# Parts of a layer's later stages made in earlier ones, two heads' keys loaded during the recurrence, and halved padding writes

## The edit

The loads of the first two heads' keys move from the attention block to just before the last group of keys of the recurrence, into a buffer that held the parts of `x`; the query of the last step moves to the attention's units, which now make 19; one of the last two stores of keys is issued from the scalar engine. In the attention the values of the third and fourth batch are made within the first unit, the keep-busy matmuls there fall away, and the exponential's table is asked for earlier. In the conditioned attention the padding of `q_rows` and `k_rows` is written in halves, the first one after the first two normalised tiles, the padding of `v` later, and the first two tiles are halved earlier. Weight chunk 0 of the feed-forward, and the router's logits, the shared gate and the two parts of `yT` for the first three batches, are made within the conditioned attention. The feed-forward makes the rest, computes the gate by a tanh in place of a sigmoid, and spreads the router's chain over its first three units. Its core:

```diff
+def load_keys(sp, kh, k_kept, k_in, h):
+    sp.dma_start(kh[:, h % 2, :, 0:H1 - 1, :], k_kept[h][:, :, 0:H1 - 1, :]).then_inc(k_in[h % 2], 16)
...
-        x_part = sb("x_part", [P, 2, J, B, T], FP16)
+        x_part = kh[:].rearrange("p e q h n -> p (e q h n)").rearrange("p (w j b t) -> p w j b t", w=2, j=J, b=B)
...
-            return (h, c) if h >= 0 else None
+            return (h, c) if h >= 0 and t < T - 1 else None
...
-                first = n * KSET % H1
+                if n == (T - QB) // KSET - 1:
+                    sp.wait_ge(k_out[0], 16 * (T - QB) // KSET)
+                    sp.wait_ge(r_psum, T - QB + 1)
+                    for h in range(2):
+                        load_keys(sp, kh, k_kept, k_in, h)
                 sp.wait_ge(k_lo, (n + 1) * KSET)
-                for q in range(2):
-                    sp.dma_start(k_kept[first:first + KSET, :, q, n * KSET // H1, :].rearrange("h p n -> p h n"),
-                                 k_made[:, n % 2, q]).then_inc(k_out[n % 2], 16)
+                keep(sp, n, 0)
+                if n < (T - QB) // KSET - 1:
+                    keep(sp, n, 1)
...
-            keep_busy(pe, R[0][:], w_one[:, 0, 0:P], w_two[:, 0, 0:HALF], 4)
+            keep_busy(pe, R[0][:], w_one[:, 0, 0:P], w_two[:, 0, 0:HALF], 3)
...
+            act.wait_ge(k_lo, T - QB)
+            keep(act, (T - QB) // KSET - 1, 1)
...
-        left = [(H1 - 2, c) for c in range(H1 - LATE, H1)] + [(H1 - 1, c) for c in range(H1)]
+        left = [(H1 - 2, c) for c in range(H1 - LATE - 1, H1)] + [(H1 - 1, c) for c in range(H1)]
...
-            sp.wait_ge(k_out[0], 16 * (T - QB) // KSET)
-            load_keys(0)
-            load_keys(1)
...
             first_group(0)
-            keep_busy(pe, S[0][:], w_part("v", 0, 0)[:, 0:P], w_part("v", 0, 0)[:, 0:HALF], 4)
             pe.wait_ge(k_ready, 1)
             pe.wait_ge(k_in[0], 16)
             scores(0)
             first_group(1)
-            first_group(2)
-            first_group(3)
...
                     else:
-                        pe.wait_ge(v_ready, B)
+                        first_group(2)
                     pe.wait_ge(p_ready, u + 1)
                     turned(u)
+                    if u == 0:
+                        first_group(3)
...
-                if u == 1:
+                if u == 2:
                     pe.wait_ge(bo_ready, 1)
+                    pe.wait_ge(v_ready, B)
...
             key_hi(0, first_keys)
+            nc.scalar.activation(root[:], ones[0:1, 0:1], ACT.Exp)
             first_value_hi(0)
             exps(0)
             first_value_hi(1)
-            first_value_hi(2)
-            first_value_hi(3)
...
+                if u == 0:
+                    first_value_hi(2)
...
+                if u == 0:
+                    first_value_hi(3)
...
-            at = n % (3 if t < TILES else 4 if t < TILES + 2 else 5)
+            at = n % (3 if t < TILES else 4 if t < TILES + 2 or t >= AHEAD else 5)
...
+            def ahead_of_ffn(b):
+                pe.wait_ge(turn_read, turn_of["y", b] + 1)
+                if b:
+                    pe.wait_ge(ffn["lg_read"], b)
+                else:
+                    kind, n = last[4]
+                    pe.wait_ge(mx_done if kind == "score" else exp_done, n + 1)
+                    pe.wait_ge(ffn["w_in"], 48)
+                for j in range(J):
+                    pe.matmul(bk[4][:, 0:T], ffn["gv"][:, j, :], yT[:, j, batch_cols(b)],
+                              start=(j == 0), stop=(j == J - 1))
+                for tc in range(TC):
+                    for j in range(J):
+                        mm = pe.matmul(bk[4][:, T + tc * E:T + (tc + 1) * E], yT[:, j, tile_cols(b * TC + tc)],
+                                       ffn["gw"][:, j, :], start=(j == 0), stop=(j == J - 1))
+                mm.then_inc(y_in, 1)
...
+                if t >= AHEAD and (t - AHEAD) % 2 == 0 and (t - AHEAD) // 2 < B - 1:
+                    ahead_of_ffn((t - AHEAD) // 2)
...
+                if t == TILES - 1:
+                    nc.scalar.activation(rms[0:1, 0:1], ident[0:1, 0:1], ACT.Exp)
...
+                b = (t - AHEAD - 1) // 2
+                if (t - AHEAD) % 2 == 1 and 0 <= b < B - 1:
+                    act.wait_ge(y_in, b + 1)
+                    nc.scalar.activation(ffn["gate"][:, batch_cols(b)], bk[4][:, 0:T], ACT.Tanh, scale=0.5)
+                    nc.scalar.activation(ffn["lg"][:, b * TC:(b + 1) * TC, :].rearrange("p i e -> p (i e)"),
+                                         bk[4][:, T:T + TC * E], ACT.Copy).then_inc(ffn["lg_read"], 1)
...
-                if b >= TC:
-                    halved(b - TC)
+                if b < TC:
+                    halved(b)
...
-            nc.gpsimd.memset(q_rows[:, :, :, 3 * SLOT:], 0.0).then_inc(pads, 1)
+            pool.wait_ge(xn_ready, TC)
+            nc.gpsimd.memset(q_rows[:, 0:TILES // 2, :, 3 * SLOT:], 0.0).then_inc(pads, 1)
             rest(0)
             rest(1)
-            nc.gpsimd.memset(k_rows[:, :, :, 3 * SLOT:], UNIT).then_inc(pads, 1)
-            nc.gpsimd.memset(v[:, :, :, DH2:], 1.0).then_inc(pads, 1)
+            nc.gpsimd.memset(k_rows[:, 0:TILES // 2, :, 3 * SLOT:], UNIT).then_inc(pads, 1)
+            nc.gpsimd.memset(q_rows[:, TILES // 2:, :, 3 * SLOT:], 0.0).then_inc(pads, 1)
+            nc.gpsimd.memset(k_rows[:, TILES // 2:, :, 3 * SLOT:], UNIT).then_inc(pads, 1)
...
+            nc.gpsimd.memset(v[:, :, :, DH2:], 1.0).then_inc(pads, 1)
+            pool.wait_ge(k_lo, TILES)
+            pool.wait_ge(xt_psum, TILES)
+            pool.wait_ge(ffn["wf_in0"], 16)
+            temp = qk[:].rearrange("p a n -> p (a n)")
+            split_chunk(nc, pool, ffn, 0, temp[:, 0:6 * P], y_temp, 0)
...
+            for b in range(B - 1):
+                cols = batch_cols(b)
+                raw = temp[:, 0:J * T].rearrange("p (j t) -> p j t", j=J)
+                pool.wait_ge(turn_read, turn_of["y", b] + 1)
+                if b:
+                    pool.wait_ge(ffn["y_ready"], 2 * b)
+                nc.gpsimd.tensor_scalar(x_hi[:, :, cols], yT[:, :, cols], YS, 0.0, ALU.mult, ALU.add)
+                nc.gpsimd.tensor_scalar(raw, yT[:, :, cols], YS, 0.0, ALU.mult, ALU.add).then_inc(y_temp, 1)
+                pool.wait_ge(y_temp, 3 + b)
+                nc.gpsimd.tensor_tensor(x_lo[:, :, cols], raw, x_hi[:, :, cols],
+                                        ALU.subtract).then_inc(ffn["y_ready"], 1)
+                pool.wait_ge(ffn["lg_read"], b + 1)
+                nc.gpsimd.tensor_scalar(ffn["gate"][:, cols], ffn["gate"][:, cols], 0.5, 0.5,
+                                        ALU.mult, ALU.add).then_inc(ffn["y_ready"], 1)
...
+def split_chunk(nc, pool, a, c, big, written, made):
+    par = c % 2
+    for n, (cols, ready) in enumerate(((slice(0, 4 * P), a["gu_ready"]), (slice(4 * P, 6 * P), a["d_ready"]))):
+        if "free" in a and c >= 2:
+            pool.wait_ge(a["free"][n], 2 * (c - 2) + 2)
+        nc.gpsimd.tensor_scalar(a["w_hi"][:, par, cols], a["wf"][:, par, cols], WFS, 0.0, ALU.mult, ALU.add)
+        nc.gpsimd.tensor_scalar(big[:, cols], a["wf"][:, par, cols], WFS, 0.0,
+                                ALU.mult, ALU.add).then_inc(written, 1)
+        pool.wait_ge(written, made + n + 1)
+        nc.gpsimd.tensor_tensor(a["w_lo"][:, par, cols], big[:, cols], a["w_hi"][:, par, cols],
+                                ALU.subtract).then_inc(ready, 1)
...
-    CW_AT = 3
+    CW_AT = 4
...
-            for i in range(TILES):
+            for i in range(TILES - TC, TILES):
                 for j in range(J):
                     mm = pe.matmul(LB[:, i * E:(i + 1) * E], yT[:, j, i * P:(i + 1) * P], gw[:, j, :],
                                    start=(j == 0), stop=(j == J - 1))
             mm.then_inc(lg_psum, 1)
-            for hf in range(2):
-                for j in range(J):
-                    mm = pe.matmul((MB, UB)[hf][:], gv[:, j, :], yT[:, j, halves[hf]],
-                                   start=(j == 0), stop=(j == J - 1))
-                mm.then_inc(gate_psum, 1)
+            for j in range(J):
+                mm = pe.matmul(MB[:, 0:T], gv[:, j, :], yT[:, j, last], start=(j == 0), stop=(j == J - 1))
+            mm.then_inc(gate_psum, 1)
...
-            for hf in range(2):
-                nc.scalar.activation(y_hi[:, :, halves[hf]], yT[:, :, halves[hf]], ACT.Copy,
-                                     scale=YS).then_inc(y_hi_ready, 1)
+            nc.scalar.activation(y_hi[:, :, last], yT[:, :, last], ACT.Copy,
+                                 scale=YS).then_inc(y_hi_ready, 1)
+            act.wait_ge(gate_psum, 1)
+            nc.scalar.activation(gate[:, last], MB[:, 0:T], ACT.Tanh, scale=0.5).then_inc(gate_ready, 1)
             act.wait_ge(chain, 3)
             nc.scalar.activation(ex[:].rearrange("p i e -> p (i e)"),
                                  ex[:].rearrange("p i e -> p (i e)"), ACT.Exp).then_inc(exps, 1)
-            for hf in range(2):
```

(58 more changed lines are left out.)

124 lines of the change are left out of this document (57 added, 67 removed).

## The computation

```python
B, T, D = 4, 256, 256
# 1 GRU over T steps, then attention on its states (16 heads of 128)
x = x + attn(gru(cond_2048, x))                     # causal softmax attention, out @ Wo + bo
# 2 conditioned attention without a mask (16 heads of 16)
xn = rms_norm(x, g_norm) * (1.0 + scale) + shift    # scale, shift = cond @ W_emb + b_emb
q, k, v = split(xn @ W_qkv); q, k = rms_norm(q, g_q), rms_norm(k, g_k)
o = softmax(q @ k.T * 16 ** -0.5) @ v
y = o + o @ W_out
# 3 routed feed-forward on y: 16 experts of 176, top 4, and a shared one of 704
w, idx = top_k(softmax(y @ gate_w.T), 4)            # weights of a row sum to 1
shared = silu_mul(y @ shared_gate_up.T) @ shared_down.T * sigmoid(y @ shared_gate_vec.T)
x = x + shared + sum_over_experts(silu_mul(y @ gate_up[e].T) @ down[e].T * w[e])
```

## The kernel as it stood

| what | value |
|---|---|
| time, median of 3 runs | 1015.22 us (1012.39 to 1018.44) |
| the profiled execution's own time | 1017.57 us |
| its span in the profile | 1015.7 us |
| busy: PE, PEld, DVE, ACT, POOL | 94%, 75%, 68%, 58%, 57% |
| first matmul of the attention block | 458.89 us |
| first instruction of the conditioned attention | 660.94 us |
| first matmul of the feed-forward block | 777.60 us |

### One profiled run, no edit

The page is one execution under the profiler, slowest core; times in us unless marked ns, Lnnn a source line. Parts: engine busy times, 40 slices in busy tenths (PEclk is TensorE's granted clock), DMA queues, the critical chain, the costliest instruction groups (busy, mean ns, idle before and its releaser), DMA issues. The chain is left out here.

```text
span 1015.7 us, 37730 instructions
## 1 busy us (share of the span) xinstructions
PE 951.5 (94%) x15031; PEld 760.6 (75%) x15031; DVE 694.0 (68%) x2755; ACT 593.7 (58%) x2044; POOL 574.4 (57%) x1260
## 2 busy tenths in 40 slices
PE   3899999999999999998999999778888999999997
PEld 3799999999999999986888888545445565666664
DVE  5887777777777777775766667758863566656665
ACT  4666666666666666666777777657783433333332
POOL 2677766666666666665777765277003365556552
PEclk8555555555555555559999999999996999999999
DMA  9110111111111111113222231010000144334331
GB/s 366 46 23 15 25 24 25 25 24 17 22 25 25 25 25 24 18 21 101 71 72 72 88 130 40 1 41 1 2 2 16 32 127 125 116 109 125 127 112 42
DMA packets 79802, 58.99 MB, mean 58 GB/s; under 512 B 64886, under 2 KB 70776, under 8 KB 79116
## 3 DMA queue, kind: packets, MB, share of 16 engines
q1 hardware_dynamic: 79628, 56.58, 19.5%
HBM read 47.33 MB, written 8.98 MB: 55 GB/s over the span
## 5 line engine op out<-in xcount | busy, mean ns | idle before, releaser
L558 POOL COPY gp<-hq 128x16 f16<-128x16 f16 x256 | 68.2, 266 | 151.2 <-DVE hq L522 151.1
L598 POOL TENSOR_TENSOR q_part<-q_raw,q_part 128x64 f16<-128x64 f32 x238 | 113.6, 477 | 19.3
L335 PE MATMUL gq<-gp,wq_part 128*128 128x64 f16 x1428 | 121.1, 242 | 0.0
L1962 POOL TENSOR_SCALAR w_hi<-wf_ffn 128x512 f16<-128x512 f32 (+1 forms) x56 | 29.7, 530 | 158.5 <-POOLq L1182 69.6
L263 PE MATMUL gr<-hq,w_one 128*128 128x4 f16 x2048 | 118.0, 166 | 0.0
L319 PE MATMUL gq<-gp,raws 128*128 128x64 f16 x1440 | 115.3, 236 | 0.0
L596 POOL CAST q_part<-q_raw 128x64 f16<-128x64 f32 x238 | 111.8, 470 | 0.4
L1888 ACT ACTIVATE h_hi<-hT 128x512 f16<-128x512 f32 x56 | 35.3, 630 | 130.0 <-DVE hT L1940 130.0
L373 ACT ACTIVATE r_scan<-gr 128x8 f32<-128x8 f32 x256 | 46.3, 181 | 110.7 <-PE gr L263 110.6
L335 PEld LDWEIGHTS gq<-gp,wq_part 128*128 128x128 f16 x1428 | 94.9, 132 | 0.0
L263 PEld LDWEIGHTS gr<-hq,w_one 128*128 128x128 f16 x2048 | 94.1, 104 | 0.0
(11 more groups left out here) (271 smaller groups left out, 2955.8 us busy)
## 6 DMA issues: line engine op xcount, KB each, us to landing
wf_ffn<-in_wf SPq DMA_DIRECT2D x28, 384.0 KB, 3.1
k_kept<-k_made SPq DMA_DIRECT2D x60, 128.0 KB, 2.8
kh<-k_kept SPq DMA_DIRECT2D x16, 480.0 KB, 3.6
raw_attn<-in_pairs SPq DMA_DIRECT2D x8, 770.0 KB, 4.4
cw_of<-cw_rows SPq DMA_DIRECT2D x9, 512.0 KB, 3.4
shared<-in_wq SPq DMA_DIRECT2D x1, 2056.0 KB, 11.0
q_part<-in_wk SPq DMA_DIRECT2D x1, 2048.0 KB, 15.0
cw_of<-cw_rows SPq DMA_DIRECT2D x4, 448.0 KB, 3.6
```

The lines of the kernel that those rows point to most:

```text
L335: mm = pe.matmul(q_bank[t % 2][:, 0:B * QB].rearrange("p (b t) -> p b t", b=B), wq_part[:, w, c, j * P:(j + 1) * P], gp[:, g, j, :, h * QB ...
L558: nc.gpsimd.tensor_copy(gp[:, :, :, :, t].rearrange("p q j b -> p q (j b)"), hq[:, nxt, :, 2::3]).then_inc(h_stored, 1)
L598: nc.gpsimd.tensor_tensor(q_part[:, 1, h, :, :, c], src, q_part[:, 0, h, :, :, c], ALU.subtract).then_inc(q_split, 1)
```

## A guess before measuring

The prediction took the tensor engine, busy for 94% of the span, as the bound, with gains only at three block starts. Its terms, -3 - 1.5 - 9 + 3 + 3.5 + 0.5 = -6.5 us, gave about 1008.5 us, between 1003 and 1014.5.

## Timing with the edit

The kernel now needs 0.59% less time.

The changed kernel took 1008.58 us (median of six executions beside six of the kernel before, which took 1014.95 us in them): a ratio of 0.9941, 95% interval 0.9915 to 0.9967, or about 6.0 us less. 1008.5 us was forecast. Five of the six executions took 1006.98 to 1013.16 us (median 1007.44), and the sixth, a slow one of 4083.33 us, is left out of the ratio. The medians alone differ by 6.4 us with it and by 7.5 us without it.

The account below looks back on a forecast made before the run.

Parts of the forecast that it names:

- First product 9 us earlier: Feed-forward's start: with only a quarter of the logits and gate left there, its first product comes 9 us earlier.
- Moved work, 3.5 us given back in the conditioned attention: Conditioned attention: three quarters of logits and gate run there beside engines busy for 80 to 90%; 3.5 us charged.
- Low clock 3 us: Feed-forward's start: if the clock rises no sooner, products run at half speed for some 5 us; 2.5 to 3 lost.
- router's chain 0.5 us: Feed-forward: the router's chain, placed between the first units, may cost 0.5 us.
- Attention's start 3 us earlier: Attention's start: keys loaded, one query less and two groups of values behind them bring the units about 3 us earlier.
- Conditioned attention's start 1.5 us earlier: Conditioned attention's start: padding written after the first two normalised tiles and in halves frees about 1.5 us.
- The named way to a loss: Conditioned attention: added work stalls in-order queues 8 us or more, low clock met again at feed-forward's start; 1017 us; slower 0.09.

## Afterwards

### Why the prediction was right in its total, though not in its terms

The kernel became 6.0 us faster (ratio 0.9941, interval 0.9915 to 0.9967; medians 1014.95 and 1008.58 us), and 1008.5 us had been forecast. The largest cause is that work of the feed-forward's start is made inside the conditioned attention: three quarters of the router's logits and of the shared gate, and, by the GpSimd engine, weight chunk 0 and three quarters of the parts of `yT`. The feed-forward's first product starts 4.56 us after the last sum of `yT` and not 13.28. With all these pieces put back, and the rest of the change left in, the kernel took 1012.53 us (ratio 0.9978, 0.9964 to 0.9991): they are worth 3.7 of the 6.0 us. With the logits and gate alone ahead, and the GpSimd's pieces back in the feed-forward, the first product came at the same 4.56 us, so the logits and gate alone move it; the kernel took 1010.84 us (ratio 0.9958, 0.9946 to 0.9970), 2.0 of the 3.7 us. The attention's new start is worth most of the rest, 1.6 us by the profiles.

The forecast was a sum of six terms, and here is each, by stretches of the profiles before and after, counted from the end of the recurrence.

- **First product 9 us earlier.** It came 8.7 us earlier. One batch's gate and logits take 2.05 and 1.86 us at the half clock that holds there, so a quarter of both stays in the way, as forecast.
- **Moved work, 3.5 us given back in the conditioned attention.** From its start to the last sum of `yT`, without the last product, it grew from 111.84 to 114.38 us; with the 0.1 us gained at its start (below), the moved work costs 2.6 us. A batch's gate and logits hold the tensor engine there for 1.76 us (761.52 to 763.28), three of them for 5.3 us; by that difference about half of it fell into time in which the engine waited. It comes with the logits and gate: with chunk 0 and the parts made in the feed-forward the stretch is 114.19 us, as long.
- **Low clock 3 us, router's chain 0.5 us.** These terms were put too high. From the first product to the end the time grew by 1.9 us (225.83 to 227.71), not 3.5, and the two costs overlap instead of adding up. By the first product of the down projection 1.6 us had been lost (5.76 us after the first product before, 7.37 after): the clock was at 0.50 in 780 to 785 us, the first 24 products took 6.91 us, and the vector engine stood idle for 1.50 us ahead of its first `prod` (788.00), so that the chain was hidden. In the two kernels whose clock was full from the first product on (with keep-busy matmuls, and with the attention's old start) the way to the down projection took 6.91 us, as now the chain was in the way of `prod`. To the end they took 227.3 and 227.2 us, only 0.4 to 0.5 us less than at half clock. And the low stretch had begun some 5 us later than before (0.63 in 770 to 775 us before, 0.65 in 775 to 780 after, both times behind the last steps in which the tensor engine waits for the vector engine), so that the last product of the conditioned attention took 3.15 us, not 3.78: 0.6 us back. In all clock and chain cost 1.3 us.
- **Attention's start 3 us earlier.** This term was mis-sized. The first unit's transposes did come 3.0 us earlier, counted from the recurrence's end (11.60 to 8.62 us). But the block ended only 1.4 us earlier (203.66 to 202.26). The prediction had said itself that the moved values are still paid inside the units, some 1.3 us a group, and then put the unpaid 3 us into the sum. By the fourth unit 1.7 us were left (20.38 to 18.64 us). With the old start put back the kernel took 1011.35 us (ratio 0.9964, 0.9949 to 0.9979), by times 2.3 us of gain for the new start; the profiles, five with it and two without, say 1.6 us.
- **Conditioned attention's start 1.5 us earlier.** This term is absent. It was read off one pair of instructions, and that pair did get quicker (2.18 to 0.61 us). The first product there came 2.0 us earlier after the block's start (5.49 to 3.53 us). But the halves of the padding did not vanish: three memsets of 0.96 us now stand in a row beside the third pair of normalised tiles, which took 3.72 us. The sum of squares behind it on the vector engine waited, the scalar engine waited for that sum ahead of its next copy of `v`, the tensor engine idled for 2.79 us until that copy, and the first transposes of `q_rows` came at 13.20 us, against 13.30. Both starts had some 3 us of half clock in them; in the two profiles without any there, the transposes came at 12.33 us with the padding's old order and at 13.07 with the new. With the old order the kernel took 1008.98 us (ratio 0.9935, 0.9916 to 0.9955), no more than with the new.

The rows fit a rule of the Trainium skill (SBUF — State Buffer, "Who interferes with whom"): when a vector instruction in a two-port mode and a GpSimd instruction want their shared port pair, the one that starts first has it for its whole length and the other stands still. The trace agrees in that the pair, begun at 665.73 us and 0.03 us behind a GpSimd instruction, ends 0.4 us after the last of the three memsets (669.45 and 669.05), having got no turn among them.

So the failing step is "3 us and 1.5 us for the two attention starts": it brought 1.5 us, not 4.5. That was made up by what was given back: 2.6 + 1.9 - 0.6 = 3.9 us where 7.0 had been charged. The right total is luck: it came from two errors of 3 us with opposite signs.

The named way to a loss, a stall of 8 us or more in the conditioned attention with the low clock met again, did not come: the clock was met again, but the stretch grew by 2.5 us.

The clock was not worth curing either. With keep-busy matmuls that held it at 1.00 from 770 to 795 us the kernel took 1009.34 us, ratio 0.9941 (0.9924 to 0.9958), the same as without. The way to the last sum, with the added matmuls on it, was no shorter in spite of the quicker last product, and behind it the vector engine, busy for 4.2 to 4.3 of 5 us with the router's chain and the first units, became what the tensor engine waited for: the first product of the down projection came 0.46 us sooner, no more.

Not settled: whether chunk 0 and the parts of `yT` made ahead are worth the 1.7 us that the ratios show and the profiles don't (552.35 us from the recurrence's end to the kernel's end without them, 552.06 with them), and why one of the six executions took 4083.33 us.

### What to carry to other kernels

Follow a start that comes earlier to the end of its block before it goes into a sum: here 3.0 us at the first unit were 1.4 at the last, and 2.0 at the first product were 0.1 at the first transposes. Work moved off a block boundary into a block with short waits was a good trade here: 8.7 us gone at the boundary for 2.6 us inside. Before spending matmuls on the clock, look which engine would be next; and move a memset only to where the other engine of its port has nothing urgent, since splitting it moves the wait along.

### What the runs showed of the hardware

**A granted clock on record can be wrong.** In the profile of the kernel with the feed-forward's pieces put back, the granted clock reads 1.00 (2.4 GHz) through the recurrence, where the kernel after has 0.50 (1.2 GHz), and the same 100 us hold the same work. Windows of both, first of that kernel, then of the kernel after (columns as in the earlier trace rows):

```profile
200.00:300.00 100.00, 100.00 (x2517) 93.70 (x2516) 72.30 (x410) 65.27 (x293) 62.48 (x177) 1.00 0.15 24
```

```profile
200.00:300.00 100.00, 100.00 (x2498) 93.43 (x2496) 72.56 (x412) 65.80 (x294) 62.42 (x175) 0.50 0.16 25
```

It would be easy to read from this that the recurrence's small matmuls don't feel the clock. But right behind the recurrence, still under 1.00 on record, twelve products of 256 columns took 2.75 us in that kernel. Twelve of the same shape took 1.47 us in the kernel after at 1.00. The last three keep-busy matmuls of the recurrence, of 512 columns, say the same: 1.47 us in both kernels (at 457.04 and 458.27 us), where three like them take 0.81 us at 1.00 (at 664.29 us). The timeline of each kernel, in the same order:

```profile
459.37 2.75 PE L801 MATMUL OB<-w_first_attn,gp 128*128 128x256 f16 x12
```

```profile
463.33 1.47 PE L801 MATMUL acc<-w_first_attn,gp 128*128 128x256 f16 x12
```

So the engine was at half speed there in both, and that profile's mean clock of 0.99 can't be set against the 0.77 of the others. Whether the small matmuls would be quicker at full speed is not shown. Before a granted clock carries an argument, hold it against the duration of a wide matmul in the same stretch. At the feed-forward's start the two agree: 1.99 us for the last product at 1.00, 3.78 us at 0.50.

**The low clock at a block's end moves about.** By windows of 1 us, half speed lasted from about 771.6 to 788.2 us before and from 776.5 to 786.8 us in the kernel after, but with the old attention's start only from 775.7 to 779.0 us. One profile is not enough to price it to 1 us.

**One table load less.** The feed-forward's start had two loads of a function table in the scalar engine (786.28 and 790.69 us) and has one (784.43, 1.28 us), since the gate is a tanh beside the exponential. The Trainium skill (ScalarE: Activation LUTs, "Table sets: the hidden batching unit") puts both into one table set; the trace agrees, with the tanh at 783.83 us, the exponential at 784.11 us and no load between them.
